# Ten of the sixteen low weight parts made by GpSimd instead of VectorE, with one more semaphore

## The diff under test

The low parts of ten pieces are made by GpSimd: the last three of the causal projection, the three of the second layer, the two of the output weights and the two of the gate. GpSimd waits for the high part as VectorE did, at the same place of the course. The three of the causal projection count on a semaphore of their own, since the first three, still VectorE's, count on the old one, and TensorE's two late waits look at the new one. `SPLIT_ORDER` and the course are as before.

```diff
@@ -174,6 +174,11 @@
     return [(i, (kind, p, *rest), 0) if p >= 0 else (i - 1, (kind, p + PAIRS, *rest), 0)]
 
 
+def is_late(task):
+
+    return task[0] in ("s_second", "s_out", "s_gate") or (task[0] == "s_qkv" and task[1] > 2)
+
+
 def x_done(i):
 
     return ("f_first",) if i < BATCH - 1 else ("xt",)
@@ -618,6 +623,7 @@
         rope_in = [sem(f"rope_in{k}") for k in range(2)]
         weights_in, weights_hi, weights_lo = (
             [sem(f"{name}_{part}") for name in ("Wqkv", "Lqkv0", "Lqkv1", "Wout", "Lw1")] for part in ("in", "hi", "lo"))
+        weights_late = sem("Wqkv_late_lo")
         pieces_in = [[sem(f"{name}_piece{k}") for k in range(n)] for name, n in (("Wqkv", 6), ("Lqkv0", 3), ("Lqkv1", 3))]
 
         HALF = [slice(j * HEAD, (j + 1) * HEAD) for j in range(2)]
@@ -760,7 +766,12 @@
                 kind = task[0]
                 if (i, task) == (0, ("f_first",)):
                     make_rest()
-                if kind == "norm":
+                if is_late(task):
+                    of, pieces = weight_pieces(task)
+                    for k, (high, low, raw) in enumerate(pieces, task[1] if of < 3 else 0):
+                        pool.wait_ge(weights_hi[of], k + 1)
+                        g.tensor_tensor(low, raw, high.bitcast(F32), ALU.subtract).then_inc(weights_late if of == 0 else weights_lo[of], 1)
+                elif kind == "norm":
 
                     norm_ready.wait(pool, i, task, "e")
                     g.tensor_tensor(rstd[:, :], var_eps[:, :], minus_half[:, 0:TILES], ALU.pow).then_inc(rstd_ready.sem, 1)
@@ -971,6 +982,8 @@
                 if kind[:2] == "s_":
                     of, pieces = weight_pieces(task)
                     for k, (high, low, raw) in enumerate(pieces, task[1] if of < 3 else 0):
+                        if is_late(task):
+                            continue
                         dve.wait_ge(weights_hi[of], k + 1)
                         v.tensor_tensor(low, raw, high.bitcast(F32), ALU.subtract).then_inc(weights_lo[of], 1)
                 elif kind == "f_h":
@@ -1195,7 +1208,7 @@
                     if i == 0 and p == 0:
                         keep_busy(BUSY_LATE)
                     if i == 0 and p % 4 == 0:
-                        pe.wait_ge(weights_lo[0], 5 if p else 2)
+                        pe.wait_ge(weights_late if p else weights_lo[0], 2)
                     if p == 0:
                         psum.wait_read(pe, before_it(i, task, ("xt",)), ("xt",), "x")
                     for c, m in enumerate("qk"):
@@ -1205,7 +1218,7 @@
                 elif kind == "a_v":
                     _, g, half = task
                     if i == 0 and g % 2 == 0 and half == 0:
-                        pe.wait_ge(weights_lo[0], 6 if g else 3)
+                        pe.wait_ge(weights_late if g else weights_lo[0], 3)
                     bank = psum.claim(pe, i, task, "v")
                     cols = slice(2 * HEADS * HEAD + 2 * g * P, 2 * HEADS * HEAD + 2 * (g + 1) * P)
                     for k in range(2):
```

## The computation

```python
xn = layernorm(x)
# causal attention, 16 heads of 64
Q, K, V = split(xn @ W_qkv + b_qkv)
vals = softmax(Q @ K.T / 8 + causal_mask) @ V
a = vals @ W_out + b_out
# two layers of local attention (8 heads, windows of 64) and a gated feed-forward
for l in range(2):
    q, k, v = split(shift_token(y) @ wqkv[l])          # y starts as xn
    q, k = rotary_xpos(l2norm(q) * q_scale[l], l2norm(k) * k_scale[l])
    y = y + local_attention(q, k, v) @ wo[l]
    h = layernorm(shift_token(y)) * ln_g[l] + ln_b[l]
    u, g = split(h @ w1[l] + b1[l])
    y = y + (u * gelu(g)) @ w2[l] + b2[l]
out = x + a + y
```

## Baseline

| what | value |
|---|---|
| median of 3 runs | 355.08 us (355.0 to 377.94) |
| the profiled execution's own time | 354.75 us |
| its span, slowest core | 352.6 us (cores 350.6 to 352.6) |
| TensorE busy | 332.0 us, 94% |
| VectorE busy | 298.6 us, 85% |
| ScalarE busy | 200.3 us, 57% |
| GpSimd busy | 130.9 us, 37% |
| chain of waits, by engine | TensorE 64%, VectorE 26%, issue 5%, GpSimd 3%, ScalarE 1% |
| low parts on VectorE (L975), median of one | 0.68 us at 128 x 512 (0.69 us for the local layers'), 0.86 us at 128 x 682 |

### Its profile

How to read it: one execution, slowest core, us unless ns; L and a number is a source line. 1 busy time by engine, 2 the same in 40 slices (tenths; PEclk the granted TensorE clock), 3 DMA queues, 4 the chain that set the end, 5 groups by cost and what they waited for, 6 DMA issues and landing times.

```text
span 352.6 us, 11457 instructions; the slowest of 8 cores (350.6 to 352.6 us)
## 1 busy us (share of the span) xinstructions
PE 332.0 (94%) x4586; PEld 254.7 (72%) x4586; DVE 298.6 (85%) x853; ACT 200.3 (57%) x363; POOL 130.9 (37%) x137
## 2 busy tenths in 40 slices
PE   8879988889999999899999999899999999899993
PEld 3566766776687758786788877776888777776871
DVE  4799998998898999969988799799788998778464
ACT  3957666364668827346587753344776673544640
POOL 5066786000486770000887630001887710000100
PEclk9989999999999999999999999999999999999997
DMA  7994000000000060011000013000000021010000
GB/s 196 282 301 108 3 3 2 5 2 2 2 3 2 1 164 5 3 30 35 0 3 2 3 32 79 3 2 2 2 3 3 3 58 52 31 33 2 2 2 30
DMA packets 5443, 13.15 MB, mean 37 GB/s; under 512 B 784, under 2 KB 1424, under 8 KB 5136
## 3 DMA queue, kind: packets, MB, share of 16 engines
q1 hardware_dynamic: 5392, 12.43, 13.0%
HBM read 8.18 MB, written 0.52 MB: 25 GB/s over the span
## 4 chain that ended last, share of the span: by engine, by line
PE 64%; DVE 26%; issue 5%; POOL 3%; ACT 1%; DVEq 0%; POOLq 0%; ACTq 0%
PE bank L1301 7%; PE bank L1177 7%; PE bank L1170 7%; PE bank L1269 6%; PE bank L1172 6%; PE bank L1171 6%; DVE bank L1013 4%; PE bank L1316 3%; DVE below L1034 3%; PE bank L1363 3%; PE bank L1289 3%; DVE scratch L1071 2%; PE bank L1401 2%; PE bank L1264 2%; PE bank L1162 2%
## 5 line engine op out<-in xcount | busy, mean ns | idle before, releaser
L778 POOL TENSOR_SCALAR ssc<-ss 128x8 f32<-128x8 f32 x32 | 12.7, 398 | 141.9 <-DVE ss L1078 141.3
L1013 DVE CUSTOM_DVE_ANT_0 bank<-bank,const_tables 128x128 f32<-128x128 f32 (+3 forms) x128 | 58.3, 528 | 0.8 <-PE bank L1224 0.8
L780 POOL TENSOR_TENSOR rnorm<-ssc,minus_half 128x8 f32<-128x8 f32 x32 | 53.9, 1683 | 2.7
L855 ACT ACTIVATE probs<-bank 128x512 f32<-128x512 f32 (+1 forms) x96 | 43.0, 536 | 7.0 <-PE bank L1273 6.8
L1269 PE MATMUL bank<-of_pair 64*128 64x384 f32 (+3 forms) x384 | 44.0, 347 | 0.0
L1301 PEld LDWEIGHTS bank<-Va,probs 128*64 128x64 f32 x1280 | 39.3, 138 | 4.8 <-issue 4.3
L1301 PE MATMUL bank<-Va,probs 128*64 128x65 f32 x1280 | 42.2, 224 | 0.0
L862 ACT ACTIVATE lprobs<-bank 128x512 f32<-128x512 f32 x32 | 17.4, 595 | 37.7 <-PE bank L1289 37.7
L1269 PEld LDWEIGHTS bank<-of_pair 64*128 64x128 f32 x384 | 30.8, 187 | 1.1
L892 ACT ACTIVATE scratch<-bank 128x512 f32<-128x512 f32 x32 | 19.4, 606 | 16.4 <-PE bank L1172 10.6
L1170 PE MATMUL bank<-Lqkv_hi,shifted_hi 128*128 128x512 f32 x48 | 23.1, 482 | 4.0 <-DVE Lqkv_lo L975 3.9
(11 more groups left out here) (148 smaller groups left out, 857.5 us busy)
## 6 DMA issues: line engine op xcount, KB each, us to landing
V_shifted<-Vf SPq DMA_DIRECT2D x4, 520.0 KB, 4.6
V_shifted<-Vf SPq DMA_DIRECT2D x4, 390.0 KB, 6.3
Wqkv_raw<-in_W_qkv SPq DMA_DIRECT2D x6, 256.0 KB, 7.6
Lqkv_raw<-in_wqkv SPq DMA_DIRECT2D x6, 256.0 KB, 9.5
x_res<-in_x SPq DMA_DIRECT2D x4, 256.0 KB, 2.9
rope_t<-in_rope SPq DMA_DIRECT2D x2, 512.0 KB, 7.0
Lw_raw<-in_w SPq DMA_DIRECT2D x2, 341.0 KB, 10.2
Wout_raw<-in_W_out SPq DMA_DIRECT2D x2, 256.0 KB, 8.5
```

The source lines that it names most:

```text
L780: g.tensor_tensor(rnorm[s][:, :], ssc[:, :], minus_half[:, :], ALU.pow).then_inc(rnorm_ready.sem, 1)
L855: psum.raise_read(a.activation(probs[j][:, at:at + n], psum.bank(i, task, (u, j))[:, 0:n], ACT.Exp, scale=float(HEAD) ** -0.5), i, task, ( ...
L1013: ins = v.tensor_tensor_reduce(psum.bank(i, task, (u, j))[:, at:at + n], psum.bank(i, task, (u, j))[:, at:at + n], future[:, SEQ - n:SEQ], ...
```

## Timing with the edit

The edit cost 2.1% of the run time.

The changed kernel took 362.35 us (median of 4 runs, 361.8 to 362.8) against 355.04 us, a ratio of 1.021 with a 95% interval of 1.020 to 1.022: 7.3 us slower. One execution of the kernel before took 377.9 us, with a lower TensorE clock on some cores, and the ratio leaves it out. The prediction had 356.2 us, at most 358.8. The profiled execution took 362.8 us, with a span of 361.0 us on its slowest core, core 5, and 356.9 to 359.8 us on the others.

What follows compares the result with a forecast made beforehand. TensorE (94% busy) and VectorE (85%) were both taken to set the pace. Stalls of 2.2 and 1.4 us less 2.5 us of VectorE relief gave +1.1 us, 356.2 us, range 353.6 to 358.8.

Steps and rivals of the forecast that it cites:

- Three projection pieces ahead of the first k tile: At the k tile: it ends near 31.0 us instead of 28.44, and TensorE stands still for about 2.2 us.
- The two output pieces ahead of the second item's norm: At the second item's norm: VectorE waits 2.6 us more for rstd, and about 1.4 us of it reach TensorE.
- VectorE's relief: VectorE saves 1.3 us at 53 us, 1.7 near 76, 2.0 for second layer; half of 5.0 us reaches the end.
- The gate's pieces are moved to where GpSimd is idle: Near 76 us: VectorE saves 1.7 us for the gate weights, where GpSimd is idle or nearly so.
- The way to a faster result: TensorE's later waits take up the two stalls while most of VectorE's relief stays; would end near 353.5 us.

## Review

### Why the prediction was wrong

The change moves ten subtractions that make low weight parts from VectorE to GpSimd. Forecast were 356.2 us, 1.1 us slower; measured were 362.35, 7.3 us slower.

**The main cause is a collision between GpSimd and VectorE.** Near 79 us GpSimd makes the gate's two low parts, 1.65 us each, while VectorE runs bf16 tensor_scalars from SBUF to SBUF. Two of these stood until GpSimd's instruction ended: 1.71 and 1.67 us in place of 0.25. TensorE then waited 3.4 us for the VectorE results behind them, and lost 2.6 us against before on the one core (core 7) whose clock stayed high. On the seven others the granted clock fell from 2.4 to 1.2 GHz for a part of the next microseconds, from about the end of that wait, and they lost 1.3 to 2.7 us more. It was shown in three ways. With the gate's two parts back on VectorE the kernel took 358.0 us. With nothing but these two on GpSimd it took 359.4, against 354.8 for the kernel before. With all ten on GpSimd, but the gate's begun only when the last of the tensor_scalars was done, it took 357.0.

The Trainium skill, "SBUF — State Buffer", section "Who interferes with whom", states that GpSimd and VectorE share one pair of ports as an exclusive lock: of a tensor_scalar in a two-port mode and a GpSimd instruction, the first to start has the pair for its whole length and the other is blocked, and a subtraction with two SBUF inputs contends with a GpSimd one that reads SBUF. The trace agrees with both: 1.71 us in place of 0.25 for the first, though no run here shows the mode of these tensor_scalars. For the second, on core 7 of the changed kernel, GpSimd's subtraction and VectorE's low part of the shifted rows, 1.53 us in place of 0.68:

```profile
84.30 1.27 POOL L773 TENSOR_TENSOR Lqkv_lo<-Lqkv_raw,Lqkv_hi 128x512 fp32r<-128x512 f32 x1 [3.81 <-ACT Lqkv_hi L826]
84.58 1.53 DVE L991 TENSOR_TENSOR shifted_lo<-resid,shifted_hi 128x512 fp32r<-128x512 f32 x1
```

**Step by step.**

- *Three projection pieces ahead of the first k tile make that tile late, and TensorE loses 2.2 us.* Right. Three subtractions kept GpSimd until 26.1 us, and TensorE lost 2.4 us on a core whose clock stayed high. With these three alone on GpSimd the kernel was slower by 1.9 us (356.7 against 354.8), and that this is near the forecast is partly luck. Most cores of the kernel before have the lower clock once, near 20 us. Cores that had it there with the three moved ended at 352.4 to 352.9 us, against 351.9 to 352.6 before. What set the time were three cores that had it behind the longer wait for the k tile instead, one of them losing 1.6 us more by it. The sum had no term for the clock.
- *The two output pieces ahead of the second item's norm cost TensorE 1.4 us.* Right in kind, sized too small: 0.95 us at the transposes and 0.85 us ten microseconds on, at a wait for VectorE's results. With these two alone on GpSimd the kernel was slower by 0.5 us.
- *VectorE's relief gives back 2.5 us, half of the 5.0 us that it sheds.* Too large: 0.8 us are seen. Ahead of the norm 0.5 us came back of 1.3. At the gate none: with all ten moved but the gate's two kept apart from the tensor_scalars, and with the gate's two left on VectorE, TensorE's starts have the same steps within 0.1 us up to 110 us. For the second layer's pieces 0.3 us show where they are used. With those alone moved the kernel was 1.6 us faster, of which 0.7 us came in every variant alike (two pauses of VectorE, described under what the runs showed of the hardware) and 0.6 us have no place that I could find.
- *The gate's pieces are moved to where GpSimd is idle, and so are a gain.* **This is the step that failed.** That GpSimd is idle was read as room for work; the question was what VectorE does meanwhile. The term was booked as part of the 2.5 us gained and is +2.6 us, with 1.3 to 2.7 us of lower clock on top on most cores.
- *The way to a faster result was that slack in TensorE's later waits takes up the two stalls, at the k tile and at the norm.* None did: on a core whose clock stayed high both losses stand in full at 170 us.

The parts do not add to the whole exactly: moved alone, the projection's, the gate's, the output's and the second layer's pieces cost +1.9, +4.6, +0.5 and -1.6 us, 5.4 together against 7.3. The slowest of eight cores decides. With several waits a core can have the lower clock more than once: the slowest core of the changed kernel had it near 21, 31 and 82 us.

The trace of before held the warning. The timeline of its core 0:

```profile
57.45 1.04 POOL L791 TENSOR_TENSOR kn<-scratch,rnorm 128x512 f32<-128x512 f32 x1 [0.17 <-POOL scratch L785]
57.59 0.92 DVE L962 TENSOR_SCALAR var_eps<-mv 128x4 f32<-128x4 f32 x1
```

Line 962 is a tensor_scalar of 128 x 4. Its two instructions, min/median/max in ns:

```profile
L962 DVE TENSOR_SCALAR var_eps<-mv x2: 170/544/917, 5.0 to 57.6; 128x4 f32<-128x4 f32 x2
```

The same tiny instruction took 0.17 us once and 0.92 us the other time, and then it ended at 58.51 us, 0.02 us after GpSimd's.

### What to carry to other kernels

Before work goes from VectorE to GpSimd, look at what VectorE runs in that very stretch, and not only at whether GpSimd is idle: here a tensor_scalar from SBUF to SBUF stood until GpSimd's instruction ended, and a subtraction with two SBUF inputs took 1.53 us in place of 0.68. The hold shows as a longer VectorE instruction and never as idle time, so compare min and max of one form in the trace of before. Where the two can't be kept apart by their place in the order, one wait on a semaphore that exists can do it: here it was worth 5.3 us, and the kernel was still 2.3 us slower than before.

The time of eight cores is that of the slowest, so a wait's price is read on cores with the same clock in both kernels, and the lower clock is counted apart.

### What the runs showed of the hardware

- A held VectorE instruction counts as busy: `below` had a mean of 247 ns before and 271 ns after, over 128 instructions, for two that were held.
- Each of GpSimd's two back-to-back gate subtractions held one of VectorE's tensor_scalars, the last two of a row of eight; no second one got through between them, and the starts lie 1.6 us apart on both engines.
- The same TensorE wait of 3.4 us went with half the clock on some cores and not on others of the same execution. With only the gate's parts on GpSimd the mean granted clock from 76 to 92 us was 1.00 on two cores, 0.89 on four and 0.79 on two.
- A subtraction of 128 x 512 in f32 took 1.28 us on GpSimd and 0.68 us on VectorE. The Trainium skill, "GPSIMD Engine Reference", section "8. Key points", has VectorE about twice as fast in elementwise work; the trace agrees, with 1.9.
- VectorE can pause between two of its own instructions with no other engine in sight. The kernel before has a pause of 0.46 us near 220 us, on all eight cores ahead of the same instruction, and starts another instruction 0.35 us late near 300 us. All seven kernels with subtractions moved off VectorE lack both and gain 0.7 us there, whichever were moved. Four of the seven, the changed kernel among them, have one pause of 0.46 us at an earlier place instead (near 104 or 149 us on cores whose clock stayed high), again ahead of the same instruction on all cores, which cost TensorE 0.4 us. What makes the pauses was not tried and stays open.
